# A causal mask carried in spare contraction rows, with the row maxima sent ahead of the next load

**Profiler page.** How to read it: one execution, slowest core, us unless ns; L and a number is a source line. 1 busy time by engine, 2 the same in 40 slices (tenths; PEclk the granted TensorE clock), 3 DMA queues, 4 the chain that set the end, 5 groups by cost and what they waited for, 6 DMA issues and landing times.

```text
span 1346.1 us, 19891 instructions
## 1 busy us (share of the span) xinstructions
PE 1239.0 (92%) x7018; PEld 891.4 (66%) x7019; DVE 757.1 (56%) x1570; ACT 587.6 (44%) x1111; POOL 301.9 (22%) x328
## 2 busy tenths in 40 slices
PE   5889999999899789469999899989999999999997
PEld 4545555555344467346666688868888888888886
DVE  5567777777687287622222367487676526523313
ACT  2145655656566454213333346474543343442212
POOL 3313323323222133022222112140300420300100
PEclk9979999999899799579999999989999999999999
DMA  6251411311444224554444575235576565545562
GB/s 236 71 138 31 116 46 32 116 45 46 126 129 123 71 94 188 238 211 141 151 147 151 179 271 198 80 106 201 200 273 222 203 204 188 188 160 171 200 230 99
DMA packets 102512, 202.59 MB, mean 150 GB/s; under 512 B 12112, under 2 KB 52592, under 8 KB 99856
## 3 DMA queue, kind: packets, MB, share of 16 engines
q1 hardware_dynamic: 96096, 180.60, 39.2%
q0 software_dynamic: 6320, 20.71, 5.3%
HBM read 144.13 MB, written 56.89 MB: 149 GB/s over the span
## 4 chain that ended last, share of the span: by engine, by line
PE 49%; DVE 4%; DMA 3%; issue 1%; ACT 1%; ACTq 0%; POOL 0%; DVEq 0%; POOLq 0%
PE slot_ps_g L1224 7%; PE ps_gate L81 4%; PE ps_gate L82 4%; PE ps_gate L83 4%; PE ps_down L81 4%; PE ps_down L83 4%; PE ps_down L82 4%; PE ps_up L81 4%; PE ps_up L82 3%; PE ps_up L83 3%; PE slot_ps_y L1238 3%; PE slot_ps_x L1216 2%; DMA raw_g<-in_moe_gate_up 1%; PE ps_spare L1838 1%; PE ps_spare L81 1%
## 5 line engine op out<-in xcount | busy, mean ns | idle before, releaser
L455 DVE TENSOR_REDUCE row_max<-ps_banks 128x1 f32<-128x512 f32 (+3 forms) x352 | 214.9, 638 | 72.4 <-PE ps_banks L615 70.5
L328 ACT ACTIVATE weightsT<-ps_banks 128x512 f32<-128x512 f32 (+1 forms) x352 | 182.9, 562 | 123.2 <-PE ps_banks L633 121.6
L614 PE MATMUL ps_banks<-k_stack,q_stack 96*128 96x256 bf16 (+3 forms) x512 | 141.7, 311 | 5.0 <-DMA k_stack<-k_stack 3.8
L633 PE MATMUL ps_banks<-q_stack,k_stack 98*128 98x256 bf16 (+3 forms) x512 | 130.0, 306 | 11.5 <-DMA q_stack<-maxT 7.0
L257 POOL TENSOR_SCALAR_AFFINE_SELECT weightsT<-weightsT 128x512 f32<-128x512 f32 x128 | 79.8, 635 | 235.3 <-ACT weightsT L328 235.3
L1755 DVE TENSOR_TENSOR act<-silu,ps_up 128x512 f32<-128x512 f32 x60 | 41.2, 686 | 154.3 <-PE ps_up L83 109.1
L1224 PE MATMUL slot_ps_g<-experts,slot_xT 128*128 x376 | 95.7, 398 | 7.7 <-issue 1.7
L615 PE MATMUL ps_banks<-causal,ident 128*128 128x128 bf16 x512 | 102.2, 225 | 0.0
L1593 ACT ACTIVATE silu<-ps_gate 128x512 f32<-128x512 f32 x60 | 35.9, 599 | 145.8 <-PE ps_gate L83 145.8
L81 PE MATMUL ps_gate<-xc,gate_up_h 128*128 128x512 f32 x240 | 95.4, 398 | 4.0 <-DVE gate_up_l L1638 3.9
L81 PE MATMUL ps_down<-down_h,act_h 128*128 128x512 f32 x240 | 97.1, 405 | 2.1 <-DVE act_l L1763 2.1
(11 more groups left out here) (249 smaller groups left out, 2519.0 us busy)
## 6 DMA issues: line engine op xcount, KB each, us to landing
gate_up_h<-folded_g SPq DMA_DIRECT2D x33, 512.0 KB, 3.4
gate_up_l<-folded_g SPq DMA_DIRECT2D x33, 512.0 KB, 4.4
slot_y<-slot_y SPq DMA_DIRECT2D x47, 256.0 KB, 2.8
down_h<-folded_d SPq DMA_DIRECT2D x33, 256.0 KB, 2.7
down_l<-folded_d SPq DMA_DIRECT2D x33, 256.0 KB, 3.1
xc<-xnT SPq DMA_DIRECT2D x8, 1024.0 KB, 8.0
experts<-in_experts SPq DMA_DIRECT2D x10, 756.0 KB, 4.5
q_parts<-qkT_parts SPq DMA_DIRECT2D x48, 128.0 KB
```

What stands on the lines that cost most here:

```text
L328: nc.scalar.activation(weights(n, j)[:, hs[0]:hs[-1] + 1, 0:w], scoreT_bank(n, r)[:, 0:len(hs) * w].rearrange("p (h n) -> p h n", n=w), AC ...
L455: nc.vector.tensor_reduce(row_max[n % 2][:, at:at + (len(hs) - 1) * TPB + 1:TPB], score_bank(n, k)[:, 0:len(hs) * w].rearrange("p (h n) -> ...
L614: nc.tensor.matmul(out[:, o * w:(o + 1) * w], qs[n % BUF][0:KS, h, i * P:(i + 1) * P], ks[n % BUF][0:KS, 0:w], start=True, stop=False)
L633: last = nc.tensor.matmul(scoreT_bank(n, r)[:, o * w:(o + 1) * w], ks[n % BUF][0:KM, j * P:(j + 1) * P], qs[n % BUF][0:KM, h, j * P:T], st ...
```

**Starting point.**

| what | value |
|---|---|
| median of 3 runs | 1351.13 us (1346.39 to 1351.36) |
| profiled execution, its time | 1347.87 us |
| its span | 1346.1 us |
| TensorE busy, whole span | 1239.0 us (92%) |
| VectorE, ScalarE, GpSimd busy | 757.1, 587.6, 301.9 us |
| line 614, query-major scores, 512 matmuls | 141.7 us busy, mean 311 ns |
| line 615, causal product, 512 matmuls | 102.2 us busy, mean 225 ns |
| line 633, key-major scores, 512 matmuls | 130.0 us busy, mean 306 ns; idle before 11.5 us, 7.0 of it on the transfer of the maxima |
| from 200 to 250 us: TensorE, VectorE, ScalarE, GpSimd busy | 49.01, 38.15, 29.42, 15.72 us of 50 |

**Reference program.**

```python
q = (x @ Wq.T).reshape(b, t, H, DH).transpose(0, 2, 1, 3)      # b=4, t=512, H=32, DH=16
k = (x @ Wk.T).reshape(b, t, HKV, DH).transpose(0, 2, 1, 3)    # HKV=8, so G=4 query heads per key head
v = (x @ Wv.T).reshape(b, t, HKV, DH).transpose(0, 2, 1, 3)
q = q * cos + _rotate_half(q) * sin
k = k * cos + _rotate_half(k) * sin
scores = jnp.einsum('bhgtd,bhkd->bhgtk', qg, k) / math.sqrt(DH)
scores = jnp.where(causal, scores, finfo(float32).min)
attn = jax.nn.softmax(scores, axis=-1)
ctx = jnp.einsum('bhgtk,bhkd->bhgtd', attn, v)
```

**Modification.** The triangle and its product are gone. 32 spare rows of the stacks (96 to 127) hold powers of two such that their products sum to a large negative number where the key lies behind the query. The diagonal block now is one matmul over 128 rows, and the blocks before it another over 96 rows. The key-major scores use rows 96 and 97 for the maxima as before, so these two rows are rewritten in each step: every load brings two mask rows of queries and keys (2 more transfers), and every sending of maxima brings two rows of ones for the keys (1 more). In SP's loop the maxima stand ahead of the load. GpSimd no longer writes the ones and the triangle at the start.

```diff
-        qs = [sb(f"q_stack{i}", [KM, G, T], BF16) for i in range(BUF)]
-        ks = [sb(f"k_stack{i}", [KM, T], BF16) for i in range(BUF)]
+        qs = [sb(f"q_stack{i}", [P, G, T], BF16) for i in range(BUF)]
+        ks = [sb(f"k_stack{i}", [P, T], BF16) for i in range(BUF)]
...
                 sp.dma_start(ks[b][0:KS, :], dram.k_stack[:, g * DH:(g + 1) * DH, tok]).then_inc(s.qs_in[b], 16)
+                load_mask(b, 0, KM - KS)
+
+            def load_mask(b, lo, hi):
+                sp.dma_start(qs[b][KS + lo:KS + hi, :, :], dram.mask_query[lo:hi, :].unsqueeze(1).to_broadcast([hi - lo, G, T])).then_inc(s.qs_in[b], 16)
+                sp.dma_start(ks[b][KS + lo:KS + hi, :], dram.mask_key[lo:hi, :]).then_inc(s.qs_in[b], 16)
...
                     sp.dma_start(qs[n % BUF][KS + part:KS + part + 1, :, :], maxT[n % 2][part * G * TPB:(part + 1) * G * TPB, :]).then_inc(s.max_in[n % BUF], 16)
+                sp.dma_start(ks[n % BUF][KS:KM, :], dram.ones_rows).then_inc(s.max_in[n % BUF], 16)
...
+            for b in range(BUF):
+                load_mask(b, KM - KS, MASK_ROWS)
             store_parts(0)
...
             for n in range(ATT):
+                if n + 1 < ATT:
+                    maxima(n + 1)
                 if n + 3 < ATT:
                     load(n + 3)
-                if n + 1 < ATT:
-                    maxima(n + 1)
...
-                    pe.wait_ge(s.qs_in[n % BUF], 64 * (n // BUF + 1))
+                    pe.wait_ge(s.qs_in[n % BUF], 96 * (n // BUF + 1) + 32)
...
-                    nc.tensor.matmul(out[:, o * w:(o + 1) * w], qs[n % BUF][0:KS, h, i * P:(i + 1) * P], ks[n % BUF][0:KS, 0:w], start=True, stop=False)
-                    last = nc.tensor.matmul(out[:, o * w + i * P:(o + 1) * w], m.ident16[:], m.causal[:], start=False, stop=True)
+                    if i:
+                        nc.tensor.matmul(out[:, o * w:o * w + i * P], qs[n % BUF][0:KS, h, i * P:(i + 1) * P], ks[n % BUF][0:KS, 0:i * P], start=True, stop=True)
+                    last = nc.tensor.matmul(out[:, o * w + i * P:(o + 1) * w], qs[n % BUF][:, h, i * P:(i + 1) * P], ks[n % BUF][:, i * P:(i + 1) * P], start=True, stop=True)
...
-                    pe.wait_ge(s.max_in[n % BUF], 32 * (n // BUF + 1))
+                    pe.wait_ge(s.max_in[n % BUF], 48 * (n // BUF + 1))
```

More of the change, by code:

```diff
@@ L52 @@
 OPENING = NT - len(SIDE_AT)
-CONSTANTS = 14
+CONSTANTS = 8
 LOADS, LOAD = 10, 1512
@@ L59 @@
 EPS = 1e-5
-MASKED = -1.0e30
+MASK_ROWS, MASK_STEP, MASK_OWN, MASK_FAR = 32, 32, -5, 75
 def setup_tables():
@@ L76, in setup_tables, with mask_rows @@
     return np.stack([cos, sin], 1)
+def mask_rows():
+    group = P // MASK_ROWS
+    query = np.zeros((MASK_ROWS, P), np.uint32)
+    key = np.zeros((MASK_ROWS, P), np.uint32)
+    power = lambda e: (e + 127) << 7
+    at = [MASK_STEP * (group - 1 - 2 * i) // 2 for i in range(group)]
+    for r in range(MASK_ROWS):
+        key[r, (r + 1) * group:] = power(MASK_FAR) | 0x8000
+        for i in range(group):
+            query[r, r * group + i] = power(at[i])
+            key[r, r * group + i] = power(MASK_OWN - at[i]) | 0x8000
+    rows = np.concatenate([np.tile(query, (1, TPB)), np.tile(key, (1, TPB)), np.full((2, T), power(0), np.uint32)])
+    return (rows[:, 0::2] | rows[:, 1::2] << 16).astype(np.uint32).view(np.float32)
 def split_product(nc, out, wh, wl, xh, xl, first=True, last=True):
@@ L261, in _ @@
             nc.gpsimd.memset(m.ident16[:], 0.0).then_inc(s.const, 1)
-            nc.gpsimd.memset(m.causal[:], 0.0).then_inc(s.const, 1)
             nc.gpsimd.memset(m.eps[:], EPS).then_inc(s.const, 1)
-            pool.wait_ge(s.const, 4)
+            pool.wait_ge(s.const, 3)
             for tile in (m.ident, m.ident16):
@@ L267, in _ @@
                                         pattern=[[-1, P]], channel_multiplier=1).then_inc(s.const, 1)
-            nc.gpsimd.affine_select(out=m.causal[:], in_=m.causal[:], compare_op=ALU.is_ge, fill=MASKED, base=0,
-                                    pattern=[[-1, P]], channel_multiplier=1).then_inc(s.const, 1)
             nc.gpsimd.memset(m.v_pad[:], 0.0).then_inc(s.const, 1)
-            pool.wait_ge(s.const, 8)
+            pool.wait_ge(s.const, 6)
             nc.gpsimd.memset(m.v_pad[:, :, :, DH:DH + 1], 1.0).then_inc(s.const, 1)
[L273 to L276, removed]
             nc.gpsimd.memset(m.router_raw[:], 0.0).then_inc(s.const, 1)
@@ L337, in max_copy @@
                 if n >= 2:
-                    a.wait_ge(s.max_in[(n - 2) % BUF], 32 * ((n - 2) // BUF + 1))
+                    a.wait_ge(s.max_in[(n - 2) % BUF], 48 * ((n - 2) // BUF + 1))
                 nc.scalar.copy(maxT[n % 2][:], bank("max", n).bitcast(BF16)[0:2 * G * TPB, 0:P]).then_inc(s.maxT_ready, 1)
             nc.scalar.preload_act_table(ACT.Sqrt)
-            a.wait_ge(s.const, 4)
+            a.wait_ge(s.const, 3)
             deviation(0, TPB)
@@ L349, in _ @@
             xn_high(1)
-            a.wait_ge(s.const, 9)
+            a.wait_ge(s.const, 7)
             for t in range(OPENING):
@@ L652, in turn_context @@
                 last.then_inc(s.ctxT_done, 1)
-            pe.wait_ge(s.const, 7)
+            pe.wait_ge(s.const, 5)
             turn_norm(0)
@@ L1985, in __init__ @@
         self.ident, self.ident16 = sb("ident", [P, P]), sb("ident16", [P, P], BF16)
-        self.causal = sb("causal", [P, P], BF16)
         self.eps = sb("eps", [P, 1])
@@ L1993, in __init__ @@
     def __init__(self, nc, ins, out):
+        self.mask_query, self.mask_key, self.ones_rows = (ins["mask_rows"].bitcast(BF16)[lo:hi, :] for lo, hi in ((0, MASK_ROWS), (MASK_ROWS, 2 * MASK_ROWS), (2 * MASK_ROWS, 2 * MASK_ROWS + 2)))
         self.x, self.rope, self.mask, self.b2 = ins["x"], ins["rope"], ins["mask"], ins["b2"]
@@ L2040, in lay_out @@
         "wqT": tr(f("L0_attn_Wq")), "wkT": tr(f("L0_attn_Wk")), "wvT": tr(f("L0_attn_Wv")), "woT": tr(f("L0_attn_Wo")),
-        "rope": setup_tables(),
+        "rope": setup_tables(), "mask_rows": mask_rows(),
         "routerT": tr(f("L0_ffn_gate_w")),
```

**Outcome.** Change in run time: +1.6%.

The change made the kernel slower: 1372.14 us median of 5 runs (1364.38 to 1375.0) against 1351.13 us before. The ratio is 1.0162, 95% interval [1.0139, 1.0186], or about 21 us. The profiled execution took 1364.38 us (span 1362.6 us), so it was the fastest of the five; its trace shows 16.5 us of the loss.

A forecast was written before the change was run, and what follows sets the result against it. TensorE was taken to set the pace in the attention (busy 49.01 of 50 us). Narrower products -12 us, late steps +4 and stores +2 gave -6 us: 1345 us, range 1331 to 1359.

The forecast's parts named there:

- the steps without projection work: Attention steps 3 and 20 to 28: wait 1 to 1.5 us for the load, lose 0.4 us each, +4 us.
- the stores: At the three stores the maxima no longer wait behind the load, but the load comes later: +2 us.
- The narrower products: Attention score products lose 128 columns: 0.96 us a step possible, 0.6 us expected in 20 steps, -12 us.
- the missing third: Part of the 0.96 us not returned: key-major scores already wait 19.9 us for ScalarE; VectorE has 11 reductions a step.
- the load is in time: Steps with projection work: over 7 us pass between the maxima and the next scores, so no wait for the load.
- the path from the maxima to the scores: Sends, load, mask transfers and landing after the maxima sum to 5.9 us or more; scores begin about 5 us later.
- The other side: If added transfers land over 1 us later, late steps lose 1.5 us each, half the others stall: near 1362 us.

**Why the prediction was wrong.**

The forecast was 1345 us (1331 to 1359), faster by 6 us; the kernel took 1372.14 us and lost 21. The main cause of the outcome is the new order on SP, which makes the load of the next stacks late: with nothing but the maxima put ahead of the load, the kernel before went from 1348.61 to 1367.56 us (ratio 1.014), and with the whole change but the old order it took 1344.01 us (ratio 0.9957). Two terms of the sum failed, the steps without projection work (+4 us forecast for ten, 17.3 us measured in eight of them) and the stores (+2 us forecast, 14.4 us measured).

- **The narrower products give 0.6 us of a possible 0.96 us a step in the steps with projection work: right in size.** A product of 128 columns costs 0.06 us from start to start, and these steps went from 12.19 to 11.63 us (60.93 and 58.16 us for five), 0.55 us each. The Trainium skill, TensorE: Matmul & The Clock Gate, section "Wait — 56ns, not 53.3ns?", has 55.6 ns from start to start for such a matmul at full clock; the trace's 0.06 us agrees. The reason given for the missing third does not hold. The 19.9 us that the key-major scores "already wait" for ScalarE are all waits of weight loads, which overlap with matmuls: in the view of waits of the kernel before, 100 to 420 us, that row belongs to the queue of weight loads (66 times, 0.8 us at most), and the matmuls of that line have no row for ScalarE. What holds back the third was not tested.
- **In the steps with projection work the load is in time: right.** Five of them took 58.16 us with the maxima first and 58.18 us with the load first.
- **The steps without projection work wait for the load by 1 to 1.5 us and lose 0.4 us each, 4 us in all: a step that failed.** The mechanism was the right one, its size was five times too small: seven late steps of the attention went from 65.40 to 80.00 us, 2.1 us each, and the one early step of this kind lost 2.7 us. Putting the maxima first in the late steps alone, with the mask in place, cost 16 us. Three things were short in the sum. First, the path from the maxima to the scores was put at 5.9 us or more and took 6.97: the load begins 2.1 us after the maxima (1.5 assumed), takes 2.95 us to issue (2.7 assumed) and lands 1.9 us later (1.7 assumed, the median of the maxima's own transfers). TensorE would have been ready after 5.0 us. Second, the saved products were expected to take 0.6 us back, and in such a step they took back 0.1 us: from the first scores to the next maxima it took 4.24 us (388.56 to 392.80) against 4.34 us before. Ten of the step's 16 products lie ahead of the wait for the load, which swallows what they save. So 1.97 us more ahead of the scores and 0.10 us less behind them make the 1.87 us by which a step at full clock grew, from 9.34 to 11.21 us. Third, the clock was left out: in five of the seven late steps the granted clock fell to 0.82 to 0.89, and those took 11.05 to 12.09 us, against 10.91 and 11.21 us where it kept 1.00. With TensorE kept busy by spare matmuls in the wait, the clock of all seven stayed at 1.00, they took 78.69 us instead of 80.00, and the kernel was 0.8% faster, although it did more work and the load was just as late. By these two traces the clock cost 0.2 us in a late step, or 0.4 us if the one step with the spare matmuls that took 12.54 us is left out.
- **At the stores the shorter wait of the maxima and the later load cancel but for 2 us: the other step that failed.** The stretches around the three stores went from 76.71 to 91.12 us, 14.4 us. With the mask alone and the load first they took 84.82 us, with the order alone 87.03 us, so both parts of the change lose there: the load or the maxima, whichever is behind, waits for the stores to land. Going back to the load first only in the three steps behind the stores gave 1374.53 us, no gain, since the load of the step before still went behind its maxima and the stores began later.
- **The other side, "the added transfers land over 1 us later than this", 1362 us: half right.** The load was 1.1 us later than put, and the late steps lost 2.1 us instead of this branch's 1.5. But the branch has half of the other steps stalling too, and the steps with projection work did not stall; the loss at the stores is not in it, so that 1362 us lies nearer to the result is in part luck. What made the load late was mostly the issue times of its own parts and of the sends before it: the three small added transfers took 0.43, 0.45 and 0.27 us to issue, put at 0.3 us each, and 0.45 us more passed before the load began.

The terms of the trace, from the first to the last sending of maxima, close the account: 14.4 us (stores), 14.6 us (late steps), 2.7 us (the early step), less 9.0 us gained elsewhere, make 22.7 us, which is 377.64 less 354.95 us. Before the first and behind the last of these the profiled runs differ by 2.5 and 3.7 us the other way, and 16.5 us is left as the difference of the spans.

**What to carry to other kernels.**

A transfer that is issued ahead of need has slack that no wait in the profile shows: before, the load went out at the start of a step (378.20 us) and was needed 9.8 us later (388.00 us). Whoever moves another transfer ahead of it has to measure what is left of that slack from the time at which the other becomes ready, 5.0 us here, and sum issue time, all added pieces and landing time as the timeline has them, 6.97 us here. An estimate of 5.9 us was 1.1 us short, as much as it found over the slack, so a sum this close needs a measured time for each piece. The Trainium skill, DMA: Bandwidth & Descriptors, section "Rules for kernel authors", says to issue early and wait late; these runs agree, at 16 us for seven loads.

**What the runs showed of the hardware.**

A short stop costs more than its length. The timeline of TensorE of the kernel after, step 4:

```profile
133.46 0.34 PE L632 MATMUL ps_banks<-k_stack,q_stack 96*128 96x384 bf16 x1 [1.75 <-DMA k_stack<-in_mask_rows]
...
133.91 0.33 PE L632 MATMUL ps_banks<-k_stack,q_stack 96*128 96x384 bf16 x1
...
135.51 0.53 PE L632 MATMUL ps_banks<-k_stack,q_stack 96*128 96x384 bf16 x1
...
137.39 0.53 PE L632 MATMUL ps_banks<-k_stack,q_stack 96*128 96x384 bf16 x1
...
137.99 0.27 PE L632 MATMUL ps_banks<-k_stack,q_stack 96*128 96x256 bf16 x1
```

TensorE had stood still for 1.75 us. The same product, 0.33 us at 133.91, takes 0.53 us at 135.51 and at 137.39, and by 137.99 the speed is back (a product of 256 columns takes 0.27 us there and 0.28 us at full clock elsewhere); this step's granted clock is 0.86, a part of it at 1.2 and the rest at 2.4 GHz. The drop does not follow each stop, and the length of the stop does not decide it: the steps from 381.59 and 439.33 us had stops of 2.12 and 1.82 us and kept 1.00, while that from 392.80 us had one of 1.77 us and fell to 0.82. In the Trainium skill, TensorE: Matmul & The Clock Gate, section "HAM oscillation — how this bites in real kernels", a wait for a transfer in each round makes the clock fall again and again. The waits of its example last 3 to 5 us; in this case the late steps show falls to 0.82 to 0.89 with waits of 2.1 us at most, though not in each round.

Also, SP's time to issue the same query load varied: 1.29 us as a rule in the kernel after, and 1.6 to 2.6 us in seven of the loads between 140 and 431 us, in steps of all kinds; the kernel with the spare matmuls had one of 3.33 us. When the load has slack this does not matter: a load of 2.32 us at 195.12 us, in a step with projection work, left that step at 11.69 us, and its neighbours took 11.60 to 11.65. Without slack it was seen in the step: 12.54 us for the one with 3.33 us, at a granted clock of 1.00, against 10.86 to 11.44 us. What makes it vary was not tested.
